# A gate layer's statistics term: one product of 512 columns in place of four of 128

## What was changed

The selection by head moves from the weights to the data. `wst` holds one set of weights for all heads (its 32 rows are those of all heads together), and `sT` holds, for every head, the statistics of that head with zeros in the rows of the others. VectorE makes it with one multiplication by a mask `mine` where it had one copy, and TensorE then does one product of 32 rows and 512 columns for a tile in place of four of 32 rows and 128 columns. In the records that is two matmuls for eight. In the set-up GpSimd makes a step pattern, VectorE sums it to the mask, and TensorE sums the 32 selections of weight rows into one PSUM tile without the handshake for each head; VectorE copies it once, not four times.

```diff
-        wst = K.sb(st, "wst", [P, H, GW])
+        wst = K.sb(st, "wst", [P, GW])
-        sT = K.sb(st, "sT", [P, 2, P])
+        sT = K.sb(st, "sT", [P, 2, H, P])
+        mine = K.sb(st, "mine", [P, H])
+        step8 = K.sb(st, "step8", [P, 2, P // 8, H])
...
         def on_pool():
+            for n in range(2):
+                pool.affine_select(out=step8[:, n, :, :], in_=K.ones[:, 0:P // 8 * H].rearrange("p (q h) -> p q h", h=H),
+                                   pattern=[[-8, P // 8], [-2, H]], compare_op=ALU.is_equal, fill=0.0, base=-n,
+                                   channel_multiplier=1).then_inc(s_s8.sem, 1)
...
+                dve.wait_ge(s_s8.sem, s_s8.at(0))
+                dve.tensor_reduce(mine[:, :], step8[:, :, :, :].rearrange("p n q h -> p h (n q)"), AX, ALU.add).then_inc(s_mine.sem, 1)
...
-                for h in range(H):
-                    dve.wait_ge(s_m.sem, s_m.at(0, h + 2))
-                    dve.tensor_copy(wst[:, h, :], pS).then_inc(s_ma.sem, 1)
+                dve.wait_ge(s_m.sem, s_m.at(0))
+                dve.tensor_copy(wst[:, :], pS).then_inc(s_ma.sem, 1)
...
-                    dve.tensor_copy(sT[0:GT * 2 * NG, g % 2, :], pS[0:GT * 2 * NG, :]).then_inc(s_es.sem, 1)
+                    after(dve, s_mine, 0)
+                    r = slice(0, GT * 2 * NG)
+                    dve.tensor_tensor(sT[r, g % 2, :, :], pS[r, :].unsqueeze(1).broadcast_to([GT * 2 * NG, H, P]),
+                                      mine[r, :].unsqueeze(2).broadcast_to([GT * 2 * NG, H, P]), ALU.mult).then_inc(s_es.sem, 1)
...
-                for h in range(H):
-                    if h:
-                        pe.wait_ge(s_ma.sem, s_ma.at(0, h + 1))
-                    for n in range(NBR):
-                        for s in range(2):
-                            c = 2 * NG - 1 - (s * NG + (n // 2) * 2 * H + h * 2 + n % 2)
-                            i = pe.matmul(pS, pick[:, c:c + P], w1s[:, n, s, :], start=(n + s == 0), stop=(n == NBR - 1 and s == 1))
-                    i.then_inc(s_m.sem, 1)
+                terms = list(itertools.product(range(H), range(NBR), range(2)))
+                for h, n, s in terms:
+                    c = 2 * NG - 1 - (s * NG + (n // 2) * 2 * H + h * 2 + n % 2)
+                    i = pe.matmul(pS, pick[:, c:c + P], w1s[:, n, s, :], start=((h, n, s) == terms[0]), stop=((h, n, s) == terms[-1]))
+                i.then_inc(s_m.sem, 1)
...
-                    for h in range(H):
-                        i = pe.matmul(pM[:, h, :], wst[r, h, :], sT[r, g % 2, :], start=False, stop=True,
-                                      skip_group_check=True, tile_position=(t % GT * 2 * NG, 0))
-                    i.then_inc(s_m1.sem, 1)
+                    pe.matmul(pM[:, :, :], wst[r, :], sT[r, g % 2, :, :], start=False, stop=True,
+                              skip_group_check=True, tile_position=(t % GT * 2 * NG, 0)).then_inc(s_m1.sem, 1)
```

More of the change, by code:

```diff
@@ L1 @@
+import itertools
 from contextlib import ExitStack
@@ L911, in delta_gate_mix @@
         s_w, s_c, s_half = p.dma(1, 11 + 3 * NBR), p.sig(1, 2), p.sig(1, 2 + 4)
-        s_m, s_ma, s_tw0 = p.sig(1, 1 + H), p.sig(1, 1 + H), p.sig(1, 6 + B)
+        s_m, s_ma, s_tw0 = p.sig(1, 2), p.sig(1, 2), p.sig(1, 6 + B)
+        s_s8, s_mine = p.sig(1, 2), p.sig()
         s_ld = [p.dma(len(range(n, N, RB)), NBR) for n in range(RB)]
```

## What the kernel has to compute

```python
def stats(p):
    m = p.mean(-1, keepdims=True)
    r = jnp.sqrt(jnp.clip((p * p).mean(-1, keepdims=True), 1e-08))
    mx = p.max(-1, keepdims=True)
    return jnp.concatenate([jnp.broadcast_to(m, p.shape), jnp.broadcast_to(r, p.shape), jnp.broadcast_to(mx, p.shape)], -1)
b, l, h, d = branches[0].shape
hb = jnp.broadcast_to(hidden[:, :, None, :], (b, l, h, hidden.shape[-1]))
head_in = jnp.concatenate([hb] + [stats(p) for p in branches] + list(branches), -1)
hmid = jax.nn.gelu(head_in @ W1 + b1, approximate=False)
logits = hmid @ W2 + b2
```

## Baseline

| | before |
|---|---|
| time, median of 3 (lowest to highest) | 2104.33 us (2098.6 to 2108.16) |
| the profiled execution | 2108.59 us, span 2106.8 us |
| TensorE matmul busy | 1393.7 us, 66% of the span |
| TensorE weight load busy | 996.8 us, 47% |
| VectorE busy | 1504.7 us, 71% |
| ScalarE busy | 1022.1 us, 49% |
| GpSimd busy | 540.9 us, 26% |

### One profiled run, no edit

The page is one execution under the profiler, slowest core; times in us unless marked ns, Lnnn a source line. Parts: engine busy times, 40 slices in busy tenths (PEclk is TensorE's granted clock), DMA queues, the critical chain, the costliest instruction groups (busy, mean ns, idle before and its releaser), DMA issues. The chain is left out here.

```text
span 2106.8 us, 45772 instructions
## 1 busy us (share of the span) xinstructions
PE 1393.7 (66%) x17482; PEld 996.8 (47%) x17482; DVE 1504.7 (71%) x3073; ACT 1022.1 (49%) x1945; POOL 540.9 (26%) x438
## 2 busy tenths in 40 slices
PE   3777888883266068999999999999887200462600
PEld 2444555552266057666777666766665200241400
DVE  2788888883599425677777777877775699994046
ACT  0566666672122012567777777877785000342500
POOL 0244444444000000011211111111221000563756
PEclk8899898996578556989999999999996555676855
DMA  7244444436976636655555665563421060231355
GB/s 123 77 151 151 151 151 150 148 124 130 202 165 157 182 60 154 148 135 149 146 145 144 151 145 150 147 154 93 109 66 53 15 199 0 68 90 48 101 152 186
DMA packets 469430, 267.08 MB, mean 127 GB/s; under 512 B 248096, under 2 KB 452000, under 8 KB 468704
## 3 DMA queue, kind: packets, MB, share of 16 engines
q1 hardware_dynamic: 433248, 226.88, 40.8%
q0 software_dynamic: 8416, 21.28, 3.5%
q10 hardware_dynamic: 27552, 16.00, 3.3%
HBM read 151.34 MB, written 112.72 MB: 125 GB/s over the span
## 5 line engine op out<-in xcount | busy, mean ns | idle before, releaser
L1058 POOL TENSOR_TENSOR pr<-br,wk 128x1024 f32<-128x1024 f32 x64 | 135.8, 2121 | 764.2 <-DVE two L1309 598.8
L448 DVE SCALAR_TENSOR_TENSOR acc<-proj,cw,acc 128x512 f32<-128x512 f32 x288 | 271.1, 942 | 59.9 <-ACT acc L412 51.9
L515 PE MATMUL pP<-hT,wqkv 128*128 128x512 f32 x384 | 215.8, 691 | 66.0 <-ACT acc L412 51.5
L1758 ACT ACTIVATE hgT<-pT,scT 128x128 f32<-128x128 f32 x128 | 51.6, 453 | 263.0 <-PE pT L1740 262.9
L802 PE MATMUL pf<-vwin,band 128*96 128x88 f32 x512 | 79.3, 333 | 94.3 <-DMA band<-taps_d 94.3
L515 PEld LDWEIGHTS pP<-hT,wqkv 128*128 128x128 f32 x384 | 73.7, 213 | 132.0 <-ACT acc L412 57.1
L1158 DVE SCALAR_TENSOR_TENSOR xx<-pU,nrk,kv 128x128 f32<-128x128 f32 x256 | 77.4, 344 | 79.8 <-PE pU L1366 75.0
L1475 PE MATMUL pM<-bT,w1b 128*128 128x512 f32 x256 | 132.1, 642 | 0.0
L802 PEld LDWEIGHTS pf<-vwin,band 128*96 128x96 f32 x512 | 78.4, 198 | 95.1 <-DMA vwin<-qkv_d 50.8
L1366 PEld LDWEIGHTS pU<-state,kq 64*64 64x64 f32 x2048 | 85.8, 149 | 51.9 <-issue 47.7
L1093 ACT ACTIVATE bT<-pX 128x512 f32<-128x512 f32 x128 | 76.4, 597 | 67.8 <-PE pX L1433 67.6
(11 more groups left out here) (226 smaller groups left out, 3789.5 us busy)
## 6 DMA issues: line engine op xcount, KB each, us to landing
qkv_d<-tm SPq DMA_DIRECT2D x48, 512.0 KB, 3.0
qk_d<-sil SPq DMA_DIRECT2D x32, 512.0 KB, 3.9
kv<-qkv_d SPq DMA_DIRECT2D x128, 128.0 KB, 3.3
br<-qkv_d SPq DMA_DIRECT2D x128, 128.0 KB, 3.0
xw<-in_x SPq DMA_DIRECT2D x16, 512.0 KB, 4.8
hT_d<-hT SPq DMA_DIRECT2D x16, 512.0 KB, 3.7
band<-taps_d SPq DMA_DIRECT2D x128, 64.0 KB, 2.1
qT<-qk_d SPq DMA_DIRECT2D x64, 128.0 KB, 3.2
```

Source lines behind the costliest of these rows:

```text
L448: dve.scalar_tensor_tensor(acc[:, m % 2, :], proj[:, m, at:at + WIN], cw[:, m, tap:tap + 1], acc[:, m % 2, :], ALU.mult, ALU.add).then_inc ...
L515: i = pe.matmul(pP[:, m % 2, :], wqkv[:, k, m // 2, (m % 2) * P:(m % 2 + 1) * P], hT[:, t % 2, k, :], start=(k == 0), stop=(k == KT - 1))
L1058: pool.tensor_tensor(pr[:, :, :, :, :].rearrange("p k h n d -> p (k h n) d"), groups(t), wk[:, t // GT % 2, t % GT, :, :, :].rearrange("p ...
```

## Forecast, written ahead of the run

The prediction took TensorE's order of work as the bound in the stage's steady part. Its terms, -11 (product) - 2 (set-up) + 13 (longer write), summed to nothing: 2104 us, with a range of 2092 to 2116 us.

## On the chip

Slower: a run takes 1.3% more time than it did.

The kernel takes 2128.68 us (median of 4; 2120.19 to 2141.95) against 2106.24 us before (median of 4). The ratio is 1.0127, with a 95% interval of 1.0084 to 1.0169: slower by about 22 us.

The account below looks back on a forecast made before the run.

Parts of the forecast that it names:

- within 0.5%: The whole kernel's time stays within 0.5% of the kernel before; chance 0.58.
- What bounds the stage: In the stage's steady part TensorE's order of work bounds, busy 95.47 of 100 us; savings or waits reach the end almost whole.
- The longer write, 13 us: VectorE's masked write of sT takes 0.41 us more than the 0.28 us copy while TensorE idles, 32 times: 13 us.
- The saving on the product, 11 us: TensorE's statistics product falls from 1.08 to about 0.91 us, 0.17 us for each of 64 tiles: 11 us saved.
- The set-up, which was to save 2 us: In the set-up three handshakes go; their waits sum to 3.2 us but overlap, so 2 us saved.
- The clock, which the sum took as fixed: TensorE's granted clock was read as 0.95 in the stage's steady part; the sum has no term for a change.
- The slower case: Waits TensorE has anyway swallow the shorter product, the longer write counts in full: about 2117 us; slower by over 0.5%, chance 0.21.

## Afterwards

### Why the prediction was wrong

The prediction was 2104 us, with 2092 to 2116 as the range, and "within 0.5%" as the likeliest case. Measured were 2128.7 us, 1.27% over before. The main cause of the slowdown is TensorE's longer wait for the masked write of the statistics (29.0 us in all against 16.2 us), in itself and through the clock that is lost with it (0.784 against 0.793 over the whole run): with that write alone put into the kernel before, it took 2135.4 us against 2104.6 us, and with TensorE given ready work in that wait the whole change took 2102.5 us in place of 2128.9 us.

- **What bounds the stage: right.** The forecast was that TensorE's fixed order is the bound, so that a longer wait reaches the end whole. Where the clock stayed at its full level, the time from one write of the statistics to the next (two tiles) went from 23.23 to 23.57 us: the wait's 0.40 us, less 0.06 us that two products save.
- **The longer write, 13 us: right.** The masked write took 0.68 us, as read from another operation of the same width, and TensorE's waits for it rose from 16.2 to 29.0 us.
- **The saving on the product, 11 us: mis-sized by 9 us.** The forecast halved the 1.82 us of four 512-column records to 0.91 us for two. They took 1.05 us against 1.08 us of the eight narrow ones, so 2 us over 64 tiles. In the trace before, those four records start about 0.43 us apart (1107.35, 1107.79, 1108.21), and their first weight load starts at 1107.25, under the transposes ahead of them. The statistics product's first load starts only when its wait ends (the load at 1066.05, the product at 1066.06), and its first record lasts 0.69 us where the shortest of its shape lasts 0.59. So the pair has a fixed part of about 0.2 us beside twice 0.43 us, and 1.82 us was not twice the cost of a pair. The narrow product must have had most of this part in its 1.08 us, as the six records that went had cost only 0.03 us; that it was there is argued from these rows and not measured by itself. The page "TensorE: Matmul & The Clock Gate" of the Trainium skill, section "Why this matters for your kernels", says that a product of 32 rows takes the time of one of 128; the trace agrees, as the shortest record of 32 rows and 512 columns lasts 587 ns and one of 128 rows and 512 columns 0.59 us.
- **The set-up, which was to save 2 us: right.** It took 14.40 us in place of 16.65 us.
- **The clock, which the sum took as fixed: the other step that failed, by about 11 us.** The prediction read a granted clock of 0.95 from one window of 100 us, carried it over and put no term for it. Eight runs of the changed kernel have a mean clock of 0.784 against 0.793 in 19 runs before, and across the 19 runs before 0.001 of clock goes with 1.25 us, so about 11 us. The clock comes back to 0.793 when the wait is filled. In the profiled loop TensorE was at the lower level for 116 us against 89 us, and over the traces with the same records its busy time rose by 0.43 us for each us at that level, which makes 12 us. The same page of the Trainium skill, section "What's actually happening", says that the gate sets the clock by how busy TensorE has been lately. That agrees with the runs in which only TensorE's order was changed (0.793 against 0.784) and with the fall of the clock from 1.00 to 0.50 behind a 1.06 us wait. The section "Terms" of that page of the Trainium skill counts the penalty as the time at the lower level times one minus its share. By that the profiled loop, with its 27 us more at 0.50, would lose about 14 us, an estimate by that page; the rows give 11 to 12 us.

With the terms as measured the sum is +13 - 2 - 2 + 11, or +20 us, against 22 us measured in the medians and 23 us in the mean spans. The slower case that the prediction named, at about 2117 us (its own terms, +13 and -2, make 2115), had the right half of it (the write in full, the product's gain gone) and lacked the clock.

What is shown and what is argued: that the write brings the slowdown, that the wide product does not, and that the longer wait and the lower clock of the whole run go together are measured. The split into 13 us of waiting and 11 us of clock is worked out. It is good to about 5 us, and two kernels moved more than it says: the one with the write alone by 31 us, and the one with the filled wait by 26 us where 9.6 us of waiting and 11 us of clock make 21. In their traces the surplus is busy time at the lower clock: the loop with the write alone had 140 us at 0.50 and was busy 21 us longer than before, and the loop with the filled wait had 77 us and was busy 16 us less than that of the whole change.

Three things stay open. The clock did not fall more often in the loop of the changed kernel (21 and 23 times in its two traces, 25 before); it stayed low longer, and no run shows why. Nor does the idle time in all order it: the loops with the filled wait and with the wide product alone were idle 47 to 48 us and at 0.50 for 77 and 48 us, the loop before was idle 43 us and at 0.50 for 89 us. Last, the new order was not tried in the kernel before, so its own effect on the clock is not known.

### What to carry to other kernels

On an engine whose order is fixed and that is busy over 90%, as TensorE was here, price a change by the idle time it puts between two of that engine's instructions, and not by how many instructions it removes. The six narrow records that went had cost 0.03 us in all. When a wait on TensorE grows, look for ready work to place in it: here one block of 0.36 us, moved in every step, was worth 26 us, as the clock came back with it (0.793 against 0.784). And read the size of a pair of records from a pair whose first weight load also waits, not from half of a run of four.

### What the runs showed of the hardware that was not expected

- A stage that keeps TensorE busy 93 to 95% still has stretches at 1.2 GHz, and 0.4 us more of idle time once in about 24 us of its loop lowered the mean clock of a whole 2100 us kernel from 0.793 to 0.784.
- Such a stretch can be long against the idle time ahead of it: behind one wait of 1.06 us the clock stood at 0.50 for 13.7 us, in which TensorE was busy all the time.
- Each us at 1.2 GHz in the loop went with 0.43 us more of TensorE's busy time, over four traces with the same 10461 records in it (664.8 us with 48 us at 0.50, 678.3 with 77, 690.1 with 101, 693.9 with 116).
- Busy time rose with less work: 1412.2 us in 17098 records against 1393.7 us in 17482. With the wide product and the short write the same 17098 records took 1374.7 us:

```profile
PE 1374.7 (66%) x17098; PEld 947.8 (45%) x17098; DVE 1501.2 (72%) x3071; ACT 1020.4 (49%) x1945; POOL 542.1 (26%) x440
```
